# Lookup layer of a four-layer model: four sigmoid buffers, two in PSUM and two in SBUF, in place of two in PSUM

### What is the reference?

```python
def _L1_ffn_ref(inputs, bn_gamma, bn_beta, w_q, keys_p, down, up):
    ...
    sim = jnp.einsum('pbnhd,hkpd->pbnhk', q, keys_p)
    scores, idx = jax.lax.top_k(sim, K)
    all_scores = (scores[0][..., :, None] + scores[1][..., None, :]).reshape(b, s, NH, K * K)
    all_idx = (idx[0][..., :, None] * NK + idx[1][..., None, :]).reshape(b, s, NH, K * K)
    sc, pk = jax.lax.top_k(all_scores, K)
    indices = jnp.take_along_axis(all_idx, pk, axis=-1)
    wd = down[indices]
    hmid = jnp.einsum('bnd,bnhkd->bnhk', inputs, wd)
    hmid = jax.nn.sigmoid(sc) * jax.nn.gelu(hmid, approximate=False)
    wu = up[indices]
    return jnp.einsum('bnhk,bnhkd->bnd', hmid, wu)
```

### Which lines change?

The sigmoid buffers go from two to four. Heads with h % 4 of 0 and 1 have PSUM banks 0 to 3 as before; those with 2 and 3 have columns 2,048 to 4,095 of `W1ALL`, an SBUF tensor that is not otherwise in use in this layer. ScalarE's wait for a free buffer now goes back four heads, not two. The three instructions that write and read the buffers stay as they are.

```diff
     def sig_bank(h):
 
-        return psum[:, (h % 2) * 2 * GROUP:(h % 2 + 1) * 2 * GROUP]
+        if h % 4 >= 2:
+            return W1ALL[:, (h % 4) * 2 * GROUP:(h % 4 + 1) * 2 * GROUP]
+        return psum[:, (h % 4) * 2 * GROUP:(h % 4 + 1) * 2 * GROUP]
...
                 act.wait_ge(sum_ready, n + 1)
-                if first > 0 or h >= 2:
-
-                    act.wait_ge(gated_ready, n - 1)
+                if first > 0 or h >= 4:
+
+                    act.wait_ge(gated_ready, n - 3)
                 act.activation(sig_bank(h), pairsum[:, h % 4, :], ACT.Sigmoid).then_inc(sig_ready, 1)
```

### What did one profiled run look like?

How to read it: one execution, slowest core, us unless ns; L and a number is a source line. 1 busy time by engine, 2 the same in 40 slices (tenths; PEclk the granted TensorE clock), 3 DMA queues, 4 the chain that set the end, 5 groups by cost and what they waited for, 6 DMA issues and landing times.

```text
span 1445.8 us, 29572 instructions
## 1 busy us (share of the span) xinstructions
PE 1288.7 (89%) x9470; PEld 916.1 (63%) x9470; DVE 977.6 (68%) x3297; ACT 876.0 (61%) x1860; POOL 731.8 (51%) x679
## 2 busy tenths in 40 slices
PE   5998999999999877887887888859799999998998
PEld 1444457777777666776774444537577777776665
DVE  5777267766766689999994676523676666664566
ACT  2776556666666678788773666514566666664421
POOL 4663134444444499999983555141744444443300
PEclk9999999999999989999999999879999999998999
DMA  2007000000000200000000000052000000000000
GB/s 70 20 19 252 36 4 5 4 4 4 4 4 5 64 23 1 2 1 0 0 1 1 1 1 2 1 155 83 26 5 4 1 3 4 4 1 1 0 15 15
DMA packets 25754, 30.57 MB, mean 21 GB/s; under 512 B 4144, under 2 KB 21824, under 8 KB 25152
## 3 DMA queue, kind: packets, MB, share of 16 engines
q1 hardware_dynamic: 23056, 25.87, 5.6%
q0 software_dynamic: 1024, 2.10, 0.5%
q10 hardware_dynamic: 1584, 1.44, 0.4%
HBM read 24.29 MB, written 5.11 MB: 20 GB/s over the span
## 4 chain that ended last, share of the span: by engine, by line
PE 65%; DVE 15%; POOL 7%; issue 6%; ACT 5%; DMA 1%; DVEq 0%; ACTq 0%; POOLq 0%; SPq 0%
PE bank L1077 8%; PE bank L1042 8%; PE bank L1055 7%; DVE sb_VP L779 4%; PE bank L1008 4%; PE bank L1029 4%; PE bank L1009 4%; PE bank L1021 3%; DVE sb_both L2082 3%; POOL sb_KM L2009 3%; PE bank L442 2%; PE bank L528 2%; PE bank L2598 2%; PE bank L2115 2%; PE bank L2116 2%
## 5 line engine op out<-in xcount | busy, mean ns | idle before, releaser
L1346 POOL TENSOR_TENSOR sb_both<-sb_both,sb_winv 128x512 f32<-128x512 f32 x256 | 261.0, 1040 | 316.4 <-DVE sb_winv L1258 316.3
L1148 ACT ACTIVATE sb_both<-sb_both,sb_wneg 128x256 f32<-128x256 f32 x512 | 253.0, 495 | 126.1 <-DVE sb_wneg L1252 126.1
L2009 POOL TENSOR_TENSOR sb_KM<-sb_OT 128x1024 f32<-128x1024 f32 x128 | 240.1, 1913 | 12.2 <-DVE sb_QT L2048 4.9
L1252 DVE CUSTOM_DVE_ANT_0 sb_both<-bank,sb_pen 128x256 f32<-128x256 f32 x512 | 182.0, 420 | 0.3 <-issue 0.3
L1895 PE MATMUL bank<-sb_ident,sb_both 128*128 128x128 f32 x1024 | 137.1, 285 | 46.3 <-DVE sb_both L2082 24.0
L2082 DVE SCALAR_TENSOR_TENSOR sb_both<-sb_KM,sb_best,bank 128x1024 f32<-128x1024 f32 x128 | 158.7, 1273 | 14.1 <-ACT bank L1975 13.6
L1975 ACT ACTIVATE bank<-sb_KM 128x1024 f32<-128x1024 f32 x128 | 130.1, 1024 | 49.1 <-DVE sb_both L2082 30.5
L1895 PEld LDWEIGHTS bank<-sb_ident,sb_both 128*128 128x128 f32 x1024 | 118.6, 146 | 59.3 <-DVE sb_both L2082 33.2
L1055 PE MATMUL bank<-sb_ident,sb_both 128*128 128x128 f32 x1024 | 134.9, 275 | 12.7 <-DVE sb_QT L1265 9.9
L1055 PEld LDWEIGHTS bank<-sb_ident,sb_both 128*128 128x128 f32 x1024 | 118.7, 141 | 31.0 <-issue 16.6
L1077 PE MATMUL bank<-sb_QT,sb_VP 128*64 128x256 f32 x1024 | 126.2, 389 | 3.2 <-issue 1.6
(11 more groups left out here) (317 smaller groups left out, 2524.9 us busy)
## 6 DMA issues: line engine op xcount, KB each, us to landing
sb_ctxT_in<-in_ctxT SPq DMA_DIRECT2D x24, 128.0 KB, 2.3
routed_x<-sb_zrow SPq DMA_DIRECT2D x1, 1472.0 KB, 10.0
sb_W1ALL<-routed_x SPq DMA_DIRECT2D x5, 256.0 KB, 4.3
routed_out<-sb_both SPq DMA_DIRECT2D x5, 256.0 KB, 2.3
sb_XO<-in_ctx SPq DMA_DIRECT2D x8, 128.0 KB, 2.1
sb_WKQ<-in_WKQ SPq DMA_DIRECT2D x1, 1024.0 KB, 9.4
sb_F<-in_F SPq DMA_DIRECT2D x1, 1024.0 KB
sb_W1ALL<-in_ctxT SPq DMA_DIRECT2D x1, 1024.0 KB, 6.0
```

The costliest lines, as they stand in the source:

```text
L1148: last = act.activation(p, p, ACT.Exp, scale=-1.0, bias=wneg[:, t % 4, h, i:i + 1], accum_out=wsum[:, t % 4, h, i:i + 1])
L1252: dve.tensor_tensor_reduce(PRW[:, t % 4, h, i, :], s[:, h, i, :], mask, -1.0, BIG, ALU.add, ALU.min, wneg[:, t % 4, h, i:i + 1]).then_inc( ...
L1346: pool.tensor_tensor(p, p, winv[:, t % 4, :, i:i + 1].broadcast_to([P, 2, SEQ]), ALU.mult).then_inc(w_norm, 1)
L2009: pool.tensor_tensor(dst, s[:, h, 0, :].unsqueeze(2).broadcast_to([P, NK, NK]), s[:, h, 1, :].unsqueeze(1).broadcast_to([P, NK, NK]), ALU. ...
```

### What were the times without the change?

| | |
|---|---|
| median of 3 runs | 1446.07 us (1446.03 to 1447.42) |
| profiled execution | 1447.58 us, its span 1445.8 us |
| TensorE, VectorE, ScalarE, GpSimd busy | 1288.7, 977.6, 876.0, 731.8 us |
| granted TensorE clock, mean | 0.967 of full speed |

### Faster or slower?

Change in run time: +4.0%.

The kernel with four buffers takes 1503.82 us (median of 4 runs, 1499.94 to 1505.88) against 1446.36 us before: a ratio of 1.0395, 95% interval 1.0374 to 1.0416, 57.5 us slower. The predicted 1527 us was 23 us too high, and the time lies within the range of 1496 to 1550 us.

The account below looks back on a forecast made before the run. The prediction took GpSimd to bound the lookup layer, with VectorE close behind. Gating instructions stopping GpSimd for 5.1 us in each of 16 tiles add 81 us: 1446 + 81 = 1527 us, range 1496 to 1550 us.

Parts of the forecast that it names:

- What bounds the layer: Lookup layer: GpSimd's 128 pair sums keep it busy 239.9 of 249 us; VectorE is close behind with 229.8 us.
- VectorE would land near the same length of a tile: Lookup tile: VectorE's 14.4 us plus four waits of 1 to 1.9 us for a running sum, near 20.7 us.
- What the deeper ring saves: Lookup layer: 13.6 us of ScalarE and VectorE waits go; GpSimd waits for VectorE only 4.9 us, so about 5 us at best.
- The caution in the sum: Forecast total: 1446 + 81 = 1527 us, with none of the at best 5 us of saved waits subtracted.
- That the two engines exclude each other: Lookup layer: GpSimd and VectorE seem to exclude each other while VectorE has two SBUF inputs, as 64 gating instructions now do.
- The size of one exclusion: Lookup layer: each gating instruction stops GpSimd for 1,273 ns, four per tile 5.1 us, sixteen tiles 81 us.
- The strongest way to the other side: Lookup layer: large instructions overlap GpSimd's sums, 5 us of waits go, 1441 us; chance of faster by over 0.2%: 0.06.

### Why the prediction of 1527 us held in its direction and its range and was 23 us too high

**The main cause.** Half of the gating instructions on VectorE now read both pair sums and sigmoids from SBUF, and such an instruction and a pair sum of GpSimd, which reads SBUF as well, do not run at the same time, but for about 0.3 us of the instruction. GpSimd sets the pace of the lookup layer, and its 128 sums went from 240.1 to 301.0 us busy, 0.95 us for each of the 64 instructions (62 of the sums took 0.98 us longer, the other 66 as long as before). The layer lengthened by 60.9 us and the kernel by 57.5 us, from 1446.4 to 1503.8. With the same SBUF sigmoids but the gating's other input taken from PSUM, so that each instruction reads one tensor from SBUF, the kernel took 1446.5 us against 1446.9 before, and with only two buffers, one of them in SBUF, 1502.7 us.

The Trainium skill, "SBUF — State Buffer", section "Who interferes with whom", says that a VectorE instruction with two SBUF inputs contends with a GpSimd instruction that reads SBUF, and that one with at most one SBUF input, outside the modes that use two ports, does not. By that rule the trace agrees in both halves: 2,373 ns on average with two SBUF inputs, 1,270 to 1,277 ns with one, in the same run and in the one with the swapped input. No run changed what GpSimd reads or writes, so the condition on GpSimd's side is not tested here.

**What bounds the layer.** Said: GpSimd, with VectorE close behind. This was right. GpSimd's idle time was 12.2 us before and 12.0 us after, while VectorE's own waits changed a good deal between the kernels and left the time alone: in the run with two buffers, one in SBUF, the disturbed gating instructions averaged 1,757 ns in place of 2,373, VectorE waited 15.9 us for sigmoids, and the time stayed at 1502.7 us. That VectorE would land near the same length of a tile was right too: it was busy for 299.3 us, 18.7 us of a tile's 19.5.

**What the deeper ring saves.** Said: waits that do not set the pace, about 5 us at best. The waits went (VectorE's for ScalarE from 13.6 to 3.3 us) and of the 5 us nothing came: GpSimd still waited for VectorE's small sums of the best keys, which must be through before a tile can start, about 0.5 us at nearly every tile's start, before and after. The profile puts 4.9 us of this, at nine tiles, down to VectorE, and most of the rest to no releaser. These small sums read two SBUF tensors and are themselves held until GpSimd's running sum ends, so issuing them a little earlier, while the last sum of the tile runs, does not shorten the wait. With two buffers, one of them in SBUF, they were issued one sum earlier still, and the wait at most tile starts was 0.42 us in place of 0.56. The caution in the sum (nothing was taken off) was right.

**That the two engines exclude each other.** Read from a small group of VectorE sums in the trace of before that ended 0.39 us after GpSimd's sum, and took only 0.53 us when GpSimd was about to stop. All 16 such groups of that trace bear it out: they lasted between 0.53 and 2.07 us, and each ended 0.39 to 0.41 us after the end of a sum. It was right for the large instructions too: with two SBUF inputs they took 2,373 ns on average, with one 1,270.

**The size of one exclusion.** Here the sum failed: it is the one term that was mis-sized. It charged GpSimd the full 1,273 ns of a gating instruction, 5.1 us in each of 16 tiles, 81 us in all. Measured are 0.98 us at most and 0.95 us on average for an instruction of 1,024 elements, 3.93 us in a tile, 60.9 us in the layer. With the instruction cut to 512 elements the held-up sum was 0.45 us longer, not 0.98, and the kernel took 1474.6 us: the price follows the elements, 0.53 us for 512, and the remaining part of the 1.27 us (about 0.3) costs GpSimd nothing. The Trainium skill, "SBUF — State Buffer", section "SBUF: two separate sides", says that whichever of the two instructions starts first gets the shared pair of ports for the whole instruction. The trace puts the loss at 0.98 of 1.27 us, 61 us in the layer and not 81, and the measurement decides.

**The rest of the gap.** 81 us less 61 us is 20 of the 23 us. The other 3 us lie outside the layer: the kernel's median grew by 57.5 us, 3.4 us less than the layer. In the profiled executions the first sum of the layer began at 505.0 us and not at 507.8, and after its last sum 686.8 us followed in place of 689.4. No run here isolates these differences, and the layer's start varies by that much between executions.

**The strongest way to the other side** was that the large instructions overlap freely and the time is 1441 us. The durations rule it out: 1,284 to 3,019 ns with two SBUF inputs, 1,267 to 1,282 ns with one.

### What carries over to other kernels?

Before a buffer is moved from PSUM to SBUF, count the SBUF inputs of every VectorE instruction that reads it: where that makes two and GpSimd works from SBUF meanwhile, each such instruction takes its streaming time (here about 1 us for 1,024 elements per partition) from GpSimd, and waits itself for the end of the GpSimd instruction that runs. A short instruction with two SBUF inputs that is already in the kernel shows it in the trace: its longest duration stands far above its median (here 1,770 ns against 180) and it ends just after a GpSimd instruction. And a wait that is not on the pace-setting engine, here VectorE's 13.6 us for ScalarE, need give nothing back when it is bought off: here 10.3 us of it went and the kernel gained nothing.

### What did the runs show of the hardware that was not expected?

- The loss of GpSimd per excluded instruction is shorter than the instruction: 0.98 us for one of 1.27 us, 0.45 us for the one of 512 elements, which takes 0.75 us undisturbed. The short ones (128x64, 180 ns) seem to cost it nothing: in the kernel with two buffers, the first of a group of four ran as one pair sum ended, and the next sum still took 1,907 ns.
- Two VectorE instructions of this kind in a row do not keep GpSimd out for both. The second waits out a whole pair sum in between (5.00 us for one such pair, where two undisturbed ones would take about 2.5), and GpSimd is not starved either: the two engines take turns.
- ScalarE's sigmoid into SBUF took 1,057 ns at the median against 1,028 ns into PSUM, and none of these 128 sigmoids was lengthened by what VectorE and GpSimd do to each other:

```profile
L1977 ACT ACTIVATE bank<-sb_KM x64: 1009/1028/1030, 507.0 to 809.8; 128x1024 f32<-128x1024 f32 x64
L1977 ACT ACTIVATE sb_W1ALL<-sb_KM x64: 1056/1057/1065, 511.2 to 814.5; 128x1024 f32<-128x1024 f32 x64
```
